# A transformer block on one core: the first mixture of experts in two groups of two batches

## The diff under test

The first mixture is done in two groups of two batches, with a table of 15 blocks each, 30 in all. The first group's table is made during the last attention. The routing of the last two batches stands in the loop of blocks, in iterations 0 to 11, and the scan of batch 0 in iterations 18 to 29. For that, the first scan's rooms move to those of the attentions and of the staged weights. Shown are the constants, VectorE's part and TensorE's part; ScalarE, GpSimd and the DMA queue are reordered in the same manner.

```diff
-BLOCKS = 2 * NTOK // P + EXPERTS - 1
-EXPERT_BLOCKS = NTOK // P
-PICKS = 2 * BATCH * TT
-INDEX_GROUPS = [(0, 4), (4, BLOCKS)]
+GROUPS = 2
+GROUP_BATCHES = BATCH // GROUPS
+GROUP_TOK = NTOK // GROUPS
+GROUP_BLOCKS = 2 * GROUP_TOK // P + EXPERTS - 1
+BLOCKS = GROUPS * GROUP_BLOCKS
+EXPERT_BLOCKS = GROUP_TOK // P
+PICKS = 2 * GROUP_BATCHES * TT
+INDEX_PARTS = [(0, 4), (4, GROUP_BLOCKS), (GROUP_BLOCKS, BLOCKS)]
...
-        chunks = [Chunk(c) for c in range(DC)]
+        chunks = [Chunk(stages_room), Chunk(wf[1])]
+        def chunk_of(b, c):
+            return chunks[c if b else 0]
...
             def gather(k):
...
                 if k == 0:
-                    pool.wait_ge(rows_stored.sem, rows_stored.at(INST - 1))
+                    pool.wait_ge(act_filled.sem, act_filled.at(f"o{LAST}1"))
+                if k in (0, GROUP_BLOCKS):
+                    pool.wait_ge(rows_stored.sem, rows_stored.at(LAST if k else BATCH + GROUP_BATCHES - 1))
...
             weights_of(w - 1)
             places_of(w - 1)
+            table_rows(0)
+            blocks_of(0)
+            blocks_of(1)
             second_sum(w)
+            experts_of(0)
+            tokens_of(0)
+            tokens_of(1)
             mean_squares(w)
             outputs(LAST)
             scaled_rows(w)
             low(f"hT{LAST}", A_UP, xT_of(LAST)[:, 1], xT_of(LAST)[:, 0])
-            second_sum(LAST)
-            router(w)
-            mean_squares(LAST)
-            scaled_rows(LAST)
-            places_of(w)
-            weights_of(w)
-            router(LAST)
-            places_of(LAST)
-            block_table()
...
+                if k == 0:
+                    second_sum(LAST)
+                if k == 1:
+                    mean_squares(LAST)
+                if k == 2:
+                    scaled_rows(LAST)
+                    router(LAST - 1)
+                if k == 4:
+                    places_of(LAST - 1)
+                if k == 5:
+                    weights_of(LAST - 1)
+                if k == 6:
+                    router(LAST)
+                if k == 7:
+                    places_of(LAST)
+                if k == 8:
+                    table_rows(1)
+                if k == 9:
+                    blocks_of(2)
+                    experts_of(1)
+                if k == 10:
+                    tokens_of(2)
+                if k == 11:
+                    weights_of(LAST)
+                if k == 18:
+                    third_rows(0)
+                    wkv_norm(0)
+                if k == 19:
+                    first_keys()
+                if k == 20:
+                    wkv_exponents(0, 0)
+                if k == 21:
+                    wkv_scan(0, 0)
+                    wkv_out(0, 0)
+                if k == 22:
+                    wkv_quotient(0, 0)
+                if k == 23:
+                    third_sum(0, 0)
+                    wkv_exponents(0, 1)
+                if k == 24:
+                    wkv_scan(0, 1)
+                    wkv_out(0, 1)
+                if k == 25:
+                    wkv_quotient(0, 1)
+                if k == 26:
+                    third_sum(0, 1)
+                    last_stats(0)
+                if k == 27:
+                    last_rows(0)
+                    wkv_exponents(1, 0)
+                if k == 28:
+                    turned_low(0)
+                if k == 29:
+                    back_logits(0)
-            for c in range(BATCH + 1):
+            for c in range(1, BATCH + 1):
                 old, new, nxt = c - 1, c, c + 1
                 go = new < BATCH
+                if c == 1:
+                    back_scores(0)
+                    wkv_exponents(1, 1)
...
+            row_tokens(0)
+            row_tokens(1)
             values(LAST, 2)
             values(LAST, 3)
             outputs(LAST)
             turn_outputs(LAST)
-            second_rows(w)
-            projection(LAST)
-            router(w)
-            ranks(w)
-            second_rows(LAST)
-            router(LAST)
-            ranks(LAST)
-            for part in range(2):
-                row_tokens(part)
...
+                if k == 0:
+                    projection(LAST)
+                if k == 1:
+                    second_rows(LAST - 1)
+                if k == 2:
+                    router(LAST - 1)
+                if k == 4:
+                    second_rows(LAST)
+                    ranks(LAST - 1)
+                if k == 6:
+                    router(LAST)
+                if k == 7:
+                    ranks(LAST)
+                if k == 10:
+                    row_tokens(2)
+                if k == 20:
+                    wkv_keys(0, 0)
+                if k == 23:
+                    wkv_out_rows(0, 0)
+                    wkv_keys(0, 1)
+                if k == 26:
+                    wkv_out_rows(0, 1)
+                if k == 27:
+                    wkv_keys(1, 0)
+                if k == 28:
+                    turn_last(0)
+                if k == 29:
+                    back_logits(0)
```

More of the change, by code:

```diff
@@ L226, in kernel_body @@
         w_at = {"a": wa, "e": we, "b": wb}
-        stage = [sb(f"stage{s}", [P, E0]) for s in range(STAGES)]
+        stages_room = sb("stages", [P, STAGES * E0])
+        stage = [stages_room[:, s * E0:(s + 1) * E0] for s in range(STAGES)]
         const = sb("const", [P, C_COLS])
@@ L349, in __init__ @@
                 self.m = a[:, 5124:7428].rearrange("p (t e n) -> p t e n", t=TT, e=NE1)
[L350 to L354, removed]
+                if b == 0:
+                    self.x4T, self.x4n, self.kx = x0T, ctx, ctx
+                else:
+                    self.x4T = a[:, 7428:7940].bitcast(F16).rearrange("p (s c n) -> p s c n", s=2, c=DC)
+                    self.x4n = a[:, 7940:8452].rearrange("p (t n) -> p t n", t=TT)
+                    self.kx = a[:, 8452:8964].rearrange("p (t n) -> p t n", t=TT)
+                if b == 1:
+                    self.kx = rows[:].rearrange("p t n -> p (t n)").bitcast(F32).rearrange("p (t n) -> p t n", t=TT)
+                g = table[:, 0:1024] if b < GROUP_BATCHES else a[:, 8964:9988]
+                self.gy = g.rearrange("p (t k n) -> p t k n", t=TT, k=2)
                 self.x = xres[:, b]
-        chunks = [Chunk(c) for c in range(DC)]
+        chunks = [Chunk(stages_room), Chunk(wf[1])]
+        def chunk_of(b, c):
+            return chunks[c if b else 0]
         backs = [Back(b) for b in range(BATCH)]
@@ L390, in kernel_body, with ring_of @@
         mix_b = dve_b.banks[1]
+        def ring_of(name, ring):
+            return dve_b if name in dve_b.filled.order else ring
         turn_filled, turn_used = turn_b.filled, turn_b.used
@@ L539, in _ @@
                 split_by += todo
[L540 to L552, removed]
+            load_to(E_UNITS)
+            store_rows(LAST - 1)
             for k in range(BLOCKS):
@@ L555, in _ @@
                 sp.dma_start(y_d[k * P:(k + 1) * P, :], yM[k % 2]).then_inc(y_stored[k % 2], 16)
-                if k == 0:
+                if k == 2:
+                    store_rows(LAST)
+                    load_unit(E_UNITS)
+                if k in (4, 5):
+                    load_unit(E_UNITS + k - 3)
+                if k in (7, 8, 9):
+                    load_unit(E_UNITS + k - 4)
+                if k == 11:
+                    sp.wait_ge(dve_used.sem, dve_used.at("ix2"))
+                    for b in batches:
+                        sp.dma_start(vT[b][:], ctxT_d[b:b + 1].rearrange("o (c p) t -> p (o c) t", p=P)).then_inc(v_loaded, 16)
+                if k == 13:
+                    sp.wait_ge(dve_filled.sem, dve_filled.at(f"lg{LAST}"))
                     sp.dma_start(w2, w_d[:, FIRST_COL["b"] + W2:FIRST_COL["b"] + B_COLS]).then_inc(w2_loaded, 16)
-                if u < len(UNITS):
-                    load_unit(u)
-                    u += 1
             for b in batches:
@@ L709, in third_rows @@
                 pool.tensor_tensor(backs[b].x, backs[b].x, gy[:, :, 1, :], ALU.add).then_inc(x3_ready.sem, 1)
+            def third_rows(b):
+                for t in range(TT):
+                    weighted_rows(b, t)
+                summed_rows(b)
             def key_root(b):
@@ L729, in back_product @@
                 pool.tensor_tensor(h, h, sgC[i % SG][:, 0:n * P], ALU.mult).then_inc(back_hid.sem, 1)
[L731 to L734, removed]
-                old, nxt = c - 1, c + 1
[L736 to L742, removed]
+            w = LAST - 1
+            for u in range(unit, unit + 2):
+                split(u)
+            unit += 2
+            base(w)
+            second_root(w)
+            for k in range(3):
+                gather(k)
+            lower_rows(w)
+            for k in range(3, BLOCKS):
+                gather(k)
+                if k == 4:
+                    base(LAST)
+                if k == 5:
+                    second_root(LAST)
+                if k == 7:
+                    lower_rows(LAST)
```

(256 more changed lines are left out.)

330 lines of the change are left out of this document (137 added, 193 removed).

## The computation

```python
x = x + mha(layernorm(x), ctx, ctx)                    # 16 heads, causal
x = x + ffn(layernorm(x))                              # attention, then the first mixture:
    # h = x + attention(rms(x)); logits = rms(h) @ Wr.T; top 2 of 8 experts, softmax weights
    # y_e = (silu(h @ Wg_e.T) * (h @ Wu_e.T)) @ Wd_e.T; h + sum of weight * y_e
x = x + wkv(w, u, layernorm(x), ctx)                   # per feature, along the tokens:
    # no = max(o, u+k); A = exp(o-no); E = exp(u+k-no); y = (A*p + E*v) / (A*q + E)
    # n2 = max(w+o, k); p = exp(w+o-n2)*p + exp(k-n2)*v; q likewise; o = n2
x = x + ffn2(layernorm(x))                             # sigmoid scores, top 2 of 8 and a shared expert
```

## Where the time went without the edit

| | |
|---|---|
| median of 3 runs | 502.83 us (501.84 to 503.7) |
| the profiled execution | 503.73 us, span 501.9 us |
| mean granted TensorE clock | 0.891 |

### Profiler output for the unedited kernel

One profiled execution on the slowest core, in us unless ns is written; L12 is line 12 of the kernel. 1 busy time (PEld: TensorE's weight loads), 2 busy tenths in 40 slices (PEclk: granted clock), 3 DMA queues, 4 the chain that ended last, 5 costly groups with the idle time before them and its releaser, 6 DMA issues.

```text
span 501.9 us, 8979 instructions
## 1 busy us (share of the span) xinstructions
PE 378.9 (75%) x3196; PEld 264.1 (53%) x3196; DVE 318.2 (63%) x760; ACT 206.6 (41%) x476; POOL 250.0 (50%) x230
## 2 busy tenths in 40 slices
PE   1269889999996878511989999998001599798997
PEld 1237667677674655311456666665001266474755
DVE  5988768777766864385433343433279898979541
ACT  4014535454454345311222333333041577767552
POOL 5857696576958283273947222100581755512300
PEclk9979999999999797755798999999755599899999
DMA  7577672644828100223272221210210100000000
GB/s 245 186 243 251 213 228 99 212 135 161 277 83 245 48 23 0 64 84 88 81 242 64 64 59 48 65 44 31 74 51 13 42 0 15 10 0 22 0 24 21
DMA packets 39386, 48.34 MB, mean 96 GB/s; under 512 B 3024, under 2 KB 31568, under 8 KB 39216
## 3 DMA queue, kind: packets, MB, share of 16 engines
q1 hardware_dynamic: 37472, 42.66, 26.3%
q0 software_dynamic: 1872, 5.11, 3.9%
HBM read 34.26 MB, written 13.50 MB: 95 GB/s over the span
## 4 chain that ended last, share of the span: by engine, by line
PE 55%; DVE 26%; DMA 5%; ACT 4%; issue 4%; POOL 4%; SPq 1%; ACTq 0%; DVEq 0%
PE act_b L1534 6%; DVE nmx L1087 5%; PE dve_b L1886 5%; PE dve_b L1534 3%; PE turn_b L1534 3%; DVE work L1069 3%; PE act_b L1589 3%; PE act_b L1591 2%; PE act_b L1608 2%; PE turn_b L1807 2%; PE act_b L1818 2%; PE act_b L1820 2%; PE act_b L1819 2%; PE act_b L1797 2%; PE dve_b L1563 2%
## 5 line engine op out<-in xcount | busy, mean ns | idle before, releaser
L1087 DVE TENSOR_REDUCE nmx<-dve_b 128x2 bf16<-128x512 f32 (+1 forms) x96 | 59.8, 678 | 4.2 <-PE dve_b L1564 4.0
L787 ACT ACTIVATE probs<-act_b 128x512 f32<-128x512 f32 x96 | 50.7, 603 | 10.2 <-PE act_b L1593 10.0
L585 POOL TENSOR_TENSOR we<-stage,we 128x1024 f16<-128x1024 f32 x24 | 53.2, 2215 | 2.0
L1563 PE MATMUL dve_b<-region 128*128 128x128 f16 (+1 forms) x256 | 38.0, 258 | 14.0 <-DMA region<-stack_rows 11.3
L675 POOL DMA_INDIRECT vcols<-token_rows,index x23 | 22.3, 971 | 51.2 <-DVE probs L1335 42.0
L729 POOL TENSOR_TENSOR we<-we 128x512 f32<-128x512 f32 (+1 forms) x18 | 19.3, 1080 | 43.3 <-ACT we L969 43.3
L1339 DVE TENSOR_TENSOR probs<-turn_b,probs 128x512 f16<-128x512 f32 x23 | 15.9, 692 | 38.0 <-ACT probs L893 38.0
L1591 PE MATMUL act_b<-nmR,pick 128*128 128x256 bf16 (+1 forms) x256 | 38.2, 253 | 0.0
L1589 PE MATMUL act_b<-region 128*128 128x256 f16 (+1 forms) x128 | 37.7, 336 | 0.4 <-ACT probs L787 0.4
L1534 PE MATMUL act_b<-region,we 128*128 128x512 f16 (+1 forms) x180 | 36.0, 348 | 1.7 <-ACT we L969 0.9
L1335 DVE SCALAR_TENSOR_TENSOR probs<-dve_b,probs 128x512 f32<-128x512 f32 x23 | 15.9, 691 | 31.2 <-PE dve_b L1799 31.2
(11 more groups left out here) (251 smaller groups left out, 1012.9 us busy)
## 6 DMA issues: line engine op xcount, KB each, us to landing
stage<-in_weights SPq DMA_DIRECT2D x24, 512.0 KB, 5.1
stack_rows<-misc SPq DMA_DIRECT2D x8, 512.0 KB, 3.2
stack_rows<-misc SPq DMA_DIRECT2D x16, 256.0 KB, 3.7
region<-stack_rows SPq DMA_DIRECT2D x16, 256.0 KB, 3.2
region<-stack_rows SPq DMA_DIRECT2D x32, 128.0 KB, 3.7
stage<-in_weights SPq DMA_DIRECT2D x8, 384.0 KB, 4.1
expert_rows<-probs SPq DMA_DIRECT2D x23, 128.0 KB, 2.2
region<-in_weights SPq DMA_DIRECT2D x1, 1152.0 KB, 6.0
```

Source lines behind the costliest of these rows:

```text
L585: pool.tensor_tensor(low, s, high, ALU.subtract).then_inc(w_ready, 1)
L787: act.activation(probs[:, k % 6, :], act_b(name)[:], ACT.Exp, scale=SCORE_DOWN).then_inc(act_used.sem, 1)
L1087: dve.tensor_reduce(nmx[h][:, t, h0:h0 + nh], dve_b(name)[:].rearrange("p (h n) -> p h n", h=nh), X, ALU.max, negate=True).then_inc(dve_us ...
L1563: pe.matmul(bank[:, i, :], qbd_[:, hp, ab, t * P:(t + 1) * P], kst_[:, hp, 0:keys], start=(i == 0), stop=False, skip_group_check=True)
```

## Measured

The edit saved 0.81% of the run time.

| | before | after the change |
|---|---|---|
| median, 20 runs each | 504.12 us (501.33 to 506.35) | 499.94 us (495.93 to 502.88) |
| ratio, 95% interval | | 0.9919 (0.9896 to 0.9941) |
| span of the profiled execution | 501.9 us | 500.8 us |
| mean granted TensorE clock | 0.891 | 0.945 |

The kernel is 4 us faster, where about 20 were forecast.

A forecast was written before the change was run, and what follows sets the result against it. Two stretches without TensorE were taken to bound the kernel. The loop ends at 352.5 - 30 + 32 + 7 + 12 = 373 us; with 106 + 3 after it, 482 us, 469 to 497 in 8 of 10 cases.

The forecast's parts named there:

- both idle stretches: TensorE idle from the last attention's turned outputs (202.8 us) to 238.9, and from the last expert block (352.5) to 395.7.
- the part behind the loop: After the last expert block: the 43 us to 395.7 fall away, then 106 us plus 3 follow the loop's end.
- the moved work 19 us: In the loop of blocks: 7 us of TensorE products and transposes, plus about 12 us of TensorE stalls.
- The start: First expert product follows the last attention's turned outputs by a gather and transposes, near 209 us, 30 us earlier.
- Seven more blocks at 4.56 us, 32 us: In the loop: 30 blocks instead of 23 add 7 x 4.56, 32 us more.
- 7 us of TensorE work and 12 us of stalls in the loop: Moved products and transposes cost 7 us; VectorE work over its idle time and waits for exponentials stall TensorE 12.
- VectorE's idle 2.9 us per block: In the loop: VectorE idle for 64% of a block; moved work over 2.9 us should stall TensorE.
- the 43 us: Behind the last block: the wait to the first batch's router product at 395.7 falls away, its scan and router done.
- the 3 us: Behind the loop: added to the 106 us for late batches, giving back some 5 us, against TensorE's clock not falling.
- the second batch's exponents and the third's late gather: Behind the loop: these give back some 5 us of the 43 us that fall away.

## Afterwards

### Why the gain was a fifth of the forecast

**The main cause.** The change closes both idle stretches as meant: the first expert block comes 31.4 us sooner, and the part behind the last block is 27.6 us shorter. But the loop of blocks between them grew by 57.9 us, which takes nearly all of that back. 31.9 us of it are the seven added blocks at 4.56 us each. The largest of the rest is not work but a stand-still. In iterations 4 to 9 VectorE's small routing operations wait while GpSimd splits weights beside them (2.65 us instead of 0.18, 1.93 instead of 0.17, and the four rank writes 4.50 instead of 1.12), and TensorE waits behind VectorE, once for 7.6 us. With the splits put ahead of the loop and behind the routing, and the loads of the last weights moved with them, the loop's first ten block intervals took 17 us less and the kernel 487.98 us, a ratio of 0.9717 (0.968 to 0.9754) to the kernel before instead of 0.9919. That is 10 us by the ratios, 12 by the two medians, of the 18 that were missing.

Against the forecast's own terms the 18 us lie otherwise: the loop is 7 us over it (57.9 for 51), and the part behind the loop falls 13 us short (27.6 for 40). The forecast had allowed the moved work 19 us. Without the splits beside it that work costs 9: the loop is then 41.0 us longer than before.

The Trainium skill's page "SBUF — State Buffer", section "Who interferes with whom", has VectorE and GpSimd share one pair of ports, which an operation holds to its end; a VectorE operation with two inputs in SBUF contends with a GpSimd operation that reads SBUF, and a reduction never does. The trace agrees: the two routing operations with two inputs waited (2.65 and 1.93 us), and the reduction between them took 0.19 us beside a running split. The rank writes have one tensor input, so the two-input rule says nothing of them; they were held as well.

**The start, forecast near 209 us for the first product: right.** It came at 209.6. As forecast, TensorE's turn of the first gathered block waited for the gather, until 208.2.

**Seven more blocks at 4.56 us, 32 us: right.** Undisturbed blocks still take 4.56 us.

**7 us of TensorE work and 12 us of stalls in the loop: wrong, 26 measured over the excess of before.** The step took VectorE's idle 2.9 us per block as room for the moved work, and took the rank writes at 4.36 us as their length. The same writes took 1.11 us eleven microseconds later in the trace of before, when GpSimd's last split was over (at 226.25); the 4.36, beside splits from 217.66 on, were already the stand-still. VectorE's timeline before:

```profile
228.61 1.11 DVE L1199 TENSOR_SCALAR misc<-const,rank 128x128 f16<-128x128 f32 x4
```

Read rightly, the work was short (without the splits the routing half of the loop is 3.5 us over its blocks, the scan half 9) and its neighbour on GpSimd was the cost. What the 9 us of the scan half are was not tested.

**The part behind the loop, forecast as 40 us shorter: wrong, 27.6 measured.** The step let the 43 us from the last block's copy-out to the first batch's router product fall away, and put the late second and third batches, less what TensorE's clock gives back, at 3 us. The first batch's 43 us did fall away, and the clock did not fall behind the last block as before (0.99 instead of 0.58 from 350 to 390 us; 0.78 instead of 0.82 from 390 to 420). But another 43 us took their place: the second batch's router product came 43.1 us after the last copy-out. The forecast needed it some 29 us after: the 3 us, and the 26.4 between the first two batches' router products before. These 14 us are the whole shortfall; from that product to the end both kernels take about 79 us.

The forecast named the second batch's exponents and the third's late gather, and sized them too low. In the trace the second batch's whole scan and its layer norm lie behind the last block, and the results of the last two batches are gathered there, from 381.9 and from 410.3 us. The second batch's variance was there at 406.5 us, and its root (the inverse square root in the layer norm) stood in GpSimd's queue behind the gathers of the fourth batch until 415.4. With the root ahead of them the second batch's rows came 7.9 us sooner, but the next stage was 8.5 us longer: the third and fourth batches bind next. ScalarE, in order, took the fourth batch's statistics ahead of the second batch's scores (the sigmoid behind its router), and everything stood behind that. With the third batch's keys sooner as well VectorE idled 6.76 us before the scores. With the scores put ahead too, that wait was gone, the third batch's router product came 65.5 us after the last copy-out instead of 69.3, and the part behind the loop took 120.1 us instead of 125.5. So 5 of the 13 us are accounted for in the trace, where the timing alone does not prove them; what holds the third batch for the rest stays open. With the splits away, the keys early and the scores first together the kernel took 485.65 us, still 4 us over the forecast of 482.

### What to carry to other kernels

Before work is moved beside another engine, look at what the durations in the rows contain: an operation that takes 4.4 us in one place and 1.1 in another may be waiting for what runs beside it. Here it waited wherever GpSimd's splits ran beside it. Idle time of an in-order engine is room only for work that nothing else can hold up. And when batches are grouped to fill a gap, ask what the second group's results are late for: here 43 us behind the last block that waited for the first batch became 43 us that waited for the second.

### What the hardware showed unexpectedly

VectorE's operations that read PSUM were not held by the splits: in the kernel after, the product with the gate (L1411, 128 x 512) took 0.69 us at 232.76, while a split ran from 231.18 to 233.31. Only operations with all their inputs in SBUF waited, and of these not the reductions. The smallest could wait longest in proportion (0.18 us became 2.65).

Moving ScalarE to the exponential inside the loop costs a load of its table, and another back: 1.28 us each, as at 228.76 and 230.76 in the kernel after.
